# Two token routings: rows in memory order, a table of tokens by slot, and gathered blocks

## What was changed

Rows are stored to memory in token order, by plain DMAs, as soon as they are normalised. For each chunk DVE makes a one-hot matrix of the slot's place in its block (128 x 128) and a matrix that holds the token's lane and chunk number under its expert (and block); PE multiplies the two and sums over the chunks, which gives a table of tokens by slot. DVE turns the table into row numbers, and POOL gathers the experts' blocks from memory by them: 8 gathers in m0, 35 in m2. The scatters, the token column, the read-backs and one group of keep-busy matmuls are gone. The order of other work changes too: m0's weight folding stands behind the experts, the low parts of the whole expert's input are made by POOL instead of DVE, one set of keys is made by ACT instead of POOL, and m0's groups hold two experts instead of four.

```diff
+            def rows_away(name):                                   # SP
+                for t in range(B):
+                    sp.wait_ge(tok_ready, 4 * ROW_TURN[name] + t + 1)
+                    sp.wait_ge(tok_act, 4 * ROW_SCALE[name] + t + 1)
+                    sp.dma_start(row_d[name][t * S:(t + 1) * S, :].rearrange("(c p) d -> p c d", p=P), xs[:, C * t:C * t + C, :]).then_inc(rows_out, 16)
...
-                sp.wait_ge(sent, 16 * B * C * (1 if name == "m0" else 3))
-                for g in range(a["groups"]):
...
-                                 tok_d[name][rows, 0:D + 1].rearrange("(b p) d -> p b d", p=P)).then_inc(g_ld[g % 2], 16)
...
+            def invert_chunk(name, j, start, stop):                # PE
+                w = 2 * E * PLACED[name]["nb"]
+                return mm(ps[1][:, 0:w], rank_hot[:, j, :], named_of(name)[:, j, :, :].rearrange("p a b -> p (a b)"), start=start, stop=stop)
...
                 for t in range(B):
                     nxt = hidden(t + 1) if t + 1 < B else None
+                    if t == 0:
+                        invert_second()
                     results(t, units)
...
-                if name == "m0":
-                    mm(ps[2][:, 0:SLOTS], W("Dq"), V("sqT", 0, SLOTS), start=True, stop=True).then_inc(dq_mm, 1)
-                    pe.wait_ge(qblk_ready, 1)
-                    fold_weights()
...
-                pe.wait_ge(sent, 16 * (B * C if name == "m0" else 3 * B * C))
-                keep_busy(ps[7], BUSY // 2 + 2)
...
+                if name == "m0":                                   # behind the experts
+                    mm(ps[2][:, 0:SLOTS], W("Dq"), V("sqT", 0, SLOTS), start=True, stop=True).then_inc(dq_mm, 1)
+                    pe.wait_ge(qblk_ready, 1)
+                    fold_weights()
...
+            def keys_by_heads(name):                               # ACT, was POOL
...
+                for h in range(a["H"]):
+                    i = A(KB[name][:, :, a["nk"] * h:a["nk"] * (h + 1)], kts[:, :].rearrange("p (b k) -> p b k", b=B), ACT.Identity,
+                          scale=K(name + "_dim")[:, h:h + 1])
...
+            def places(name, counted, kk):                         # DVE, m2's branch
...
+                    link(v.tensor_reduce(position, g, AX.X, ALU.add))
+                    over, block = beyond[:, here, :], within[:, here, :]
+                    link(v.tensor_tensor(over, bc(position, [P, m, 6], [2]), bc(K("bound"), [P, m, 6], [1]), ALU.is_ge))
+                    link(v.tensor_tensor(block, over[:, :, 0:5], over[:, :, 1:6], ALU.subtract))
+                    link(v.tensor_reduce(have[:, kk], over[:, :, 1:6], AX.X, ALU.add))
+                    link(v.scalar_tensor_tensor(out=rank[:, kk], in0=have[:, kk], scalar=-float(P), in1=position, op0=ALU.mult, op1=ALU.add))
+                    v.tensor_scalar(by_lane[:, here, :], kept, K("lane"), None, ALU.mult)
+                    link(v.tensor_tensor(by_number[:, here, :], kept, number, ALU.mult))
...
+                    for o, w in ((lanes, by_lane), (numbers, by_number)):
+                        v.tensor_tensor(split_(o), bc(w[:, here, :], [P, m, E, nb_], [3]), bc(block, [P, m, E, nb_], [2]), ALU.mult)
+                v.tensor_tensor(rank_hot[:, kk, :], bc(ranks[:, :], [P, m, P], [1]), bc(rank[:, kk], [P, m, P], [2]), ALU.is_equal).then_inc(idx_ready, 1)
...
+            def rows_of(name):                                     # DVE: table to row numbers
+                dve.wait_ge(inv_mm, k + 1)
...
-            def send(name, j):                                     # POOL
-                g_.indirect_dma_start(out=tok_d[name], out_offset=bass.IndirectOffsetOnAxis(ap=to_slot[:, j:j + 1], axis=0),
...
+            def whole_low_of(t):                                   # POOL, was DVE
...
+            def gather(name, g):
+                for b in range(a["gb"]):
...
+                    g_.indirect_dma_start(out=fetched(name, g * a["gb"] + b), out_offset=None, in_=row_d[name],
+                                          in_offset=bass.IndirectOffsetOnAxis(ap=rows_at[:, at:at + 1], axis=0), bounds_check=B * S - 1,
+                                          oob_is_err=False).then_inc(g_ld[g], 16)
...
             def deliver(name, seen):
+                pool.wait_ge(rows_ready, seen + 1)
+                pool.wait_ge(rows_out, 16 * B * (seen + 1))
+                for g in range(a["groups"]):
+                    gather(name, g)
+                    if name == "m2" and g == 0:
+                        whole_low_of(B - 1)
```

More of the change, by code:

```diff
@@ L44 @@
 CAP2 += CAP2 % 2
-SKIP = 1e6
-PITCH = 144
+BIG_ROW = 1e6
 BIG = 1e30
@@ L106 @@
 BUSY = 14
+ROW_TURN = {"m0": sum(q[0] == "turn" for q in SEQ0) - 1, "m2": sum(q[0] == "turn" for q in SEQ0 + SEQ1 + SEQ2) - 1}
+ROW_SCALE = {"m0": sum(q[0] == "scale" for q in SEQ0) - 1, "m2": sum(q[0] == "scale" for q in SEQ0 + SEQ1 + SEQ2) - 1}
 WHOLE_TURN = sum(q[0] == "turn" for q in SEQ0 + SEQ1 + SEQ2) - 1
@@ L139 @@
         ("CBvb", 128), ("CBob", 128), ("Dob", 128), ("sw_b", 8)]
-CONSTS = [("ident", 128), ("tri", 128), ("ones", 128), ("first", 8), ("base0", 8), ("base2", 8), ("tokid", 16), ("pos", 5), ("chunk", C), ("parity", 2)]
+CONSTS = [("ident", 128), ("tri", 128), ("ones", 128), ("first", 8), ("number", 2 * B * C), ("lane", 1), ("bound", 6), ("chunk", C), ("parity", 2)]
 for _n, _a in ATT.items():
@@ L191, in constants @@
     out[:, slice(*CON_AT["first"])] = E - np.arange(E)
[L192 to L195, removed]
+    out[:, slice(*CON_AT["number"])] = 1 + np.arange(2 * B * C)
+    out[:, slice(*CON_AT["lane"])] = p[:, None]
+    out[:, slice(*CON_AT["bound"])] = P * np.arange(6) + 1
     out[:, slice(*CON_AT["parity"])] = p[:, None] // NK % 2 == np.arange(2)
@@ L221, in sb, with under @@
             return ctx.enter_context(nc.sbuf_tensor(name, shape, dt))
-        def under(name, shape):
-            with nc.sbuf_tensor(name, shape, F32R) as t:
+        def under(name, shape, dt=F32R):
+            with nc.sbuf_tensor(name, shape, dt) as t:
                 return t
@@ L243, in build @@
         bigR = under("bigR", [P, 4, B, S])
+        rank_hot = under("rank_hot", [P, 2 * B * C, P], BF16)
         big = sb("big", [P, 4, B, S])
@@ L272, in build @@
         kvR = under("kvR", [P, B, ATT["L3"]["R"]])
+        named = under("named", [P, 2 * B * C, 2, 5 * E], BF16)
+        named_first = under("named_first", [P, B * C, 2, E], BF16)
         kv = sb("kv", [P, NL0 + B * D])
@@ L330, in build @@
         wgt = sb("wgt", [P, 2 * B * C])
-        to_slot = sb("to_slot", [P, 2 * B * C], U32)
-        first_n = sb("first_n", [P, E])
-        dest_f = sb("dest_f", [P, 2, 5])
+        rows_at = sb("rows_at", [P, E + 5 * E], U32)
+        ranks = sb("ranks", [P, P], BF16)
+        rank = sb("rank", [P, 2 * B * C], BF16)
         dest = sb("dest", [P, 2 * E * 5], U32)
-        zero = sb("zero", [P, D + 1])
+        zero = sb("zero", [P, D])
         drop = sb("drop", [P, B * C])
@@ L339, in build @@
         qblk = sb("qblk", [P, SE, SLOTS])
+        qflat = qblk[:, :, :].rearrange("p a b -> p (a b)")
+        beyond = qflat[:, 0:96].rearrange("p (c b) -> p c b", b=6)
+        within = qflat[:, 96:176].rearrange("p (c b) -> p c b", b=5)
+        found, whose = qflat[:, 0:80], qflat[:, 80:240]
+        by_lane = kv[:, 1280:1408].rearrange("p (c e) -> p c e", e=E)
+        by_number = kv[:, 1408:1536].rearrange("p (c e) -> p c e", e=E)
         dqT = sb("dqT", [P, SLOTS])
@@ L356, in build, with fetched @@
         uu, gg, eu, eg, eb1, ebg = (flat[:, 4096 + 512 * j:4608 + 512 * j] for j in range(6))
-        xg = flat[:, 0:1290].rearrange("p (g n) -> p g n", g=2)
+        def fetched(name, q):
+            if name == "m0" or q >= 24:
+                at = D * q if name == "m0" else D * (q - 24) if q < 34 else 8192 - D
+                return flat[:, at:at + D]
+            return ring_flat[:, 4608 + D * q:4608 + D * (q + 1)]
         xgT = flat[:, 1290:2570].rearrange("p (g n) -> p g n", g=2)
@@ L364, in build @@
         ysb = qT[:, :, :].rearrange("p a b -> p (a b)")[:, 0:1280].rearrange("p (g n) -> p g n", g=2)
-        tok_d = {"m0": nc.dram_tensor("tok0", (E * CAP0, PITCH), F32, kind="Internal").ap(),
-                 "m2": nc.dram_tensor("tok2", (E * CAP2, PITCH), F32, kind="Internal").ap()}
+        row_d = {name: nc.dram_tensor(f"row_{name}", (B * S, D), F32, kind="Internal").ap() for name in ("m0", "m2")}
         res_d = {"m0": nc.dram_tensor("res0", (B * S, D), F32, kind="Internal").ap(),
@@ L383, in build @@
         zeroed, cleared = sem("zeroed"), sem("cleared")
-        idx_ready, sent = sem("idx_ready"), sem("sent")
-        g_ld = [sem("g_ld0"), sem("g_ld1")]
+        idx_ready, inv_mm, rows_ready, rows_out = sem("idx_ready"), sem("inv_mm"), sem("rows_ready"), sem("rows_out")
+        g_ld = [sem(f"g_ld{i}") for i in range(E - 1)]
         gT_m, gT_s = sem("gT_m"), sem("gT_s")
-        gy_mm, gy_sb = sem("gy_mm"), sem("gy_sb")
```

(134 more changed lines are left out.)

64 lines of the change are left out of this document (20 added, 44 removed).

## The computation

```python
logits = xf @ w_g                                   # xf: 2048 x 128, 8 experts
topv, topi = jax.lax.top_k(logits, 2)
capacity = int(2 * 1.25 * N / 8)                    # 640
mask = one_hot(swapaxes(topi, 0, 1), 8)
rank = cumsum(mask.reshape(2 * N, 8), axis=0).reshape(2, N, 8) - 1
mask = mask * (rank < capacity)                     # later tokens are dropped
...
exp_batches = einsum('nec,nd->ecd', sec_mask, xf)   # each expert's tokens
h = gelu(einsum('ecd,edh->ech', exp_batches, c_fc))
out = einsum('nec,ecd->nd', cb, einsum('ech,ehd->ecd', h, c_proj))
```

## Baseline

| | |
|---|---|
| time, median of 3 | 699.3 us (698.91 to 699.8) |
| the profiled execution | 695.35 us, span 693.5 us |
| PE busy | 525.2 us, 76% |
| DVE busy | 354.7 us, 51% |
| ACT busy | 225.4 us, 32% |
| POOL busy | 253.6 us, 37% |
| PE busy from 118 to 151 us (first routing) | 15.33 of 33 us, granted clock 0.50 |
| PE busy from 353 to 422 us (second routing) | 39.84 of 69 us, granted clock 0.68 |

### Its profile

How to read it: one execution, slowest core, us unless ns; L and a number is a source line. 1 busy time by engine, 2 the same in 40 slices (tenths; PEclk the granted TensorE clock), 3 DMA queues, 4 the chain that set the end, 5 groups by cost and what they waited for, 6 DMA issues and landing times.

```text
span 693.5 us, 8933 instructions
## 1 busy us (share of the span) xinstructions
PE 525.2 (76%) x3160; PEld 399.5 (58%) x3160; DVE 354.7 (51%) x1149; ACT 225.4 (32%) x435; POOL 253.6 (37%) x368
## 2 busy tenths in 40 slices
PE   4596984359488656796863398999359967999997
PEld 3343574338275333444652296999225356899997
DVE  5589158721487531289852014453286684333333
ACT  3531723004145410332330043332044334344441
POOL 5821957532326010283337702455356051000000
PEclk9788895559857987597555599999669966899999
DMA  9997000010530019700001111210350000000002
GB/s 298 326 249 232 29 1 1 28 36 19 188 113 1 0 31 272 238 6 0 1 22 60 50 39 40 67 57 35 93 157 1 1 0 1 1 1 1 1 0 61
DMA packets 63293, 47.85 MB, mean 69 GB/s; under 512 B 6314, under 2 KB 55110, under 8 KB 63121
## 3 DMA queue, kind: packets, MB, share of 16 engines
q1 hardware_dynamic: 59904, 41.55, 21.2%
q0 software_dynamic: 2912, 5.17, 2.1%
q10 hardware_dynamic: 432, 0.57, 0.3%
HBM read 34.75 MB, written 13.72 MB: 70 GB/s over the span
## 4 chain that ended last, share of the span: by engine, by line
PE 59%; DVE 22%; issue 5%; POOL 4%; DMA 4%; another core or an unknown queue 3%; ACT 2%; SPq 0%; ACTq 0%; DVEq 0%; POOLq 0%
PE ps L1063 9%; PE ps L1025 6%; PE ps L925 4%; PE ps L926 4%; PE ps L927 4%; DVE st L1381 3%; DVE rz L1468 3%; PE ps L611 3%; PE ps L722 2%; PE ps L950 2%; PE ps L655 2%; PE ps L623 2%; PE ps L665 2%; PE ps L788 2%
## 5 line engine op out<-in xcount | busy, mean ns | idle before, releaser
L1720 DVE SCALAR_TENSOR_TENSOR x<-ps,gate,x 128x128 f32<-128x128 f32 x128 | 36.0, 344 | 62.9 <-PE ps L1063 62.9
L1063 PEld LDWEIGHTS ps<-moe_w,big 128*128 128x128 f32 x512 | 63.3, 196 | 3.9 <-issue 1.6
L1063 PE MATMUL ps<-moe_w,big 128*128 128x128 f32 x512 | 63.7, 280 | 0.1
L2025 POOL DMA_INDIRECT res<-qT,dest x43 | 41.9, 974 | 59.2 <-DVE qT L1695 50.7
L1304 ACT ACTIVATE big<-ps,col 128x512 f32<-128x512 f32 x64 | 44.0, 688 | 59.1 <-PE ps L927 58.8
L1952 POOL DMA_INDIRECT tok<-r,to_slot x48 | 47.8, 996 | 31.9 <-DVE to_slot L1542 18.2
L1864 POOL TENSOR_SCALAR rstd<-mv 128x4 f32<-128x4 f32 x44 | 10.5, 239 | 124.4 <-DVE mv L1384 123.3
L611 PE MATMUL ps<-con,xn 128*128 128x128 f32 x128 | 31.2, 391 | 27.0 <-DVE xn L1397 20.2
L1239 ACT ACTIVATE xn<-x,negmean,rstd 128x128 f32<-128x128 f32 x48 | 21.1, 485 | 92.4 <-POOL negmean L1869 92.4
L1867 POOL TENSOR_TENSOR rstd<-rstd,half 128x4 f32<-128x4 f32 x44 | 46.0, 1045 | 0.0
L1025 PE MATMUL ps<-moe_w,big 128*128 128x128 f32 x344 | 42.9, 280 | 3.4 <-DVE qT L1695 2.2
(11 more groups left out here) (298 smaller groups left out, 1195.2 us busy)
## 6 DMA issues: line engine op xcount, KB each, us to landing
ring<-in_ew SPq DMA_DIRECT2D x21, 256.0 KB, 5.0
moe_w<-in_m0w SPq DMA_DIRECT2D x16, 256.0 KB, 6.3
moe_w<-in_m2w SPq DMA_DIRECT2D x16, 256.0 KB, 5.7
big<-res SPq DMA_DIRECT2D x12, 256.0 KB, 4.4
moe_w<-in_ew SPq DMA_DIRECT2D x11, 256.0 KB, 5.1
tok<-zero SPq DMA_DIRECT2D x1, 2580.0 KB, 20.7
ring<-in_ewg SPq DMA_DIRECT2D x9, 256.0 KB, 5.2
big<-tok SPq DMA_DIRECT2D x7, 322.5 KB, 3.2
```

The costliest lines, as they stand in the source:

```text
L1063: last = mm(ps[7 - i % 2][:, cols(c)], big[:, f, i % B, cols(c)], w[:, e, F + P * f:F + P * f + P], start=f == 0, stop=f == FC - 1)
L2025: g_.indirect_dma_start(out=res_d[name], out_offset=bass.IndirectOffsetOnAxis(ap=dest[:, at:at + 1], axis=0), in_=ysb[:, i % 2, cols(b)], ...
```

## Forecast, written ahead of the run

Both routings were taken as bound by a serial handover: POOL's scatters, SP's read-back, then PE's transposes. Net -6 us in the first routing and -16 us in the second gave 677 us, range 664 to 698.

## Measured

Run time went up by 2.8%.

The changed kernel took 719.16 us (median of 10 runs, 714.75 to 721.27) where the kernel before took 699.07 us (10 runs): a ratio of 1.0285, 95% interval 1.0257 to 1.0313. It is slower by about 20 us. In the profiled executions the span went from 693.5 to 717.5 us.

What follows compares the result with a forecast made beforehand.

Steps and rivals of the forecast that it cites:

- The first routing was to gain 6 us: First routing: transposes some 14 us earlier, less about 3 us of cold PE and 5 us of weight folding; net -6 us.
- its weight folding no longer hides: First routing: weight folding follows the experts instead of hiding behind the scatters, giving back 5 us.
- The first transposes, forecast for 140 us: First routing: table at about 135 us, first four blocks at 140, so transposes start some 14 us earlier.
- The 3 us of cold PE: First routing: about 3 us of the gain from earlier transposes is taken back by cold PE.
- The DVE index work of the second routing: Second routing: about 9.5 us of added index work on DVE replaces the 8.29 us hold.
- DVE's hold of 8.29 us: Second routing: DVE's wait of 8.29 us while the scatters run was to go.
- The 5 us estimated for the second choice: Second choice: an estimated 5 us more of gathers on POOL and small DVE operations.
- some 13.5 us of holds: Whole expert, second routing: PE's holds of 5.41, 5.35 us and a smaller one go, about 13.5 us.
- the read-back's 4.53 us and the keep-busy matmuls: Second routing, after the scatters: read-back's 4.53 us and keep-busy matmuls' 2 us go, since gathers run under the whole expert.
- the way to a slower kernel: Second routing: 35 back-to-back gathers, some 45 us, may hold PE's handshakes; experts from 428 us, about 703 us; slower 0.11.
- 3 us, counted for ACT's key copies: Second routing: ACT's 16 key copies give back 3 us of the gain.

## Review

### Why the prediction was wrong

The main cause of the measured outcome is that POOL's 35 gathers of the second routing, issued back to back, hold PE's results back, so that its experts start only when the run of gathers is over. The first transposes ran at 426.64 us, although the whole expert before them was over at 393.49 us. With these gathers replaced by as many plain reads of the same size, issued by SP in memory order, they ran at 392.10 us, and the kernel took 685.88 us where the kernel before took 694.12. The ratio to the kernel before fell from 1.0285 to 0.9888, about 28 us, more than the whole loss. The second cause is a slower expert loop: with it repaired and the hold left in, the ratio was 1.0055, about 16 us less. The forecast was 677 us, range 664 to 698; 719.16 us were measured. Point by point:

- The first routing was to gain 6 us, as its experts start earlier and its weight folding no longer hides. Right: the results of its experts are added to x from 177.42 us instead of 183.16 us, and up to the second routing's last router product the gain is 8.5 us. The first transposes, forecast for 140 us, ran at 142.80 us. The 3 us of cold PE in this sum were not measured by themselves.
- The DVE index work of the second routing was estimated to cost 9.5 us in the tiles. Right: from the last router product to the end of the last tile's index work it took 16.8 us where it had taken 6.0, and with DVE's hold of 8.29 us gone the whole expert starts 0.9 us later after that product. The 5 us estimated for the second choice are not in the forecast's sum. This work ran on DVE from 364.74 to 372.18 us, beside the whole expert's first products, and PE waited 0.87 us for its end.
- The whole expert was to lose some 13.5 us of holds, once POOL's scatters no longer ran beside it. Right, and more: from its first to its last product it went from 47.0 to 29.0 us.
- The step that failed is the next one: that the read-back's 4.53 us and the keep-busy matmuls "go too, since gathers run under the whole expert". The gathers start at 375.07 us and the last is issued at 420.77 us, while the whole expert ends at 393.49 us. They outlast it by 27 us, and through that time PE's handshakes (the signals by which the engines tell each other that a result is ready) all but stand still, as they had done beside the scatters. The wait ahead of the experts was forecast to vanish and grew from 4.1 to 33.2 us. The forecast had named this as the way to a slower kernel, at about 703 us with the experts starting no earlier than 428 us; it gave it too little chance, 0.11 for any slower kernel, though the trace before showed the same engine holding PE with the same kind of DMA. That start was close to the measured 426.64 us, and with the loop repaired and the hold left in, 1.0055 on 699.07 us is 703 us; that the measured time was 719.16 has the next reason.
- The expert loop was the second failure: it was taken as unchanged but for 3 us, counted for ACT's key copies. It went from 74.0 to 95.4 us. The diff moves the transposes of a block from one expert ahead to right before the result copies that wait behind them on DVE; an expert takes 10.96 us instead of 8.55. This line of the diff was not costed at all. With the old order of the transposes alone the loop took 82.1 us and the ratio was 1.0132. ACT's copies were mis-sized: with the keys back on POOL alone the profiled loop fell by 9.8 us (the ratio only by 0.0057, about 4 us, within its noise), and by 7.2 us (82.1 to 74.9) where the transposes had been put back already, with the ratio then at 1.0055.
- With the old order of the transposes, the keys on POOL and SP's plain reads in place of the gathers, the ratio was 0.9603, which on 699.07 us is 671 us, near the 677 us forecast. The gains in the sum were real; three costs were left out of it or set too low.

What stays open: by which path a run of indirect DMAs on POOL reaches PE. The records show PE's results arriving late at DVE, and PE itself slowing and stopping; whether its signals or its own execution is held cannot be told from them. A late fetch of PE's instructions is not seen: from 394 to 434 us the DMA records hold no packet of the instruction queues, and PE goes on at 426.64 us without one. Nor do the runs part the two properties of the gathers, that they are indirect and that POOL issues them: none issues plain DMAs from POOL. The Trainium skill, page "SBUF — State Buffer", section "Who interferes with whom", says "DMA never contends with a compute engine." SP's reads, which held nothing (first transposes at 392.10 us), agree with that; POOL's gathers do not fit it, since PE stood still for 27.8 us beside them, though by what path is not shown. The same skill's page "DMA: Bandwidth & Descriptors", section "SWDGE vs HWDGE vs iDMA", says that a core of GpSimd writes the descriptors of DMAs issued there in software; the runs set POOL's issue apart from the bytes, which is in keeping with it, and show no more of the mechanism.

### What to carry to other kernels

When the trace shows an engine's handshakes held beside a run of one kind of instruction, price a change that swaps in another run of that kind with the same hold, for as long as the run lasts, and ask what it outlasts. Let a long run of indirect DMAs on POOL end before another engine's results are needed. Cutting the run into groups took the hold away here, but the groups inside the loop cost more than that (ratio 1.0407), so where each group goes has to be priced too. In a software-pipelined loop (its stages work on different experts at the same time) a stage moved by one step is a change of its own: see which in-order queue its consumer then stands ahead of.

### What the runs showed of the hardware

How late a result of PE reached DVE depends on POOL's run of indirect DMAs. Two results come out of the whole expert's last 64 products. Counted from the start of these products, the copies of the two began after 3.77 and 7.35 us beside SP's reads, after 4.35 and 7.34 us with ten gathers in a row (the last of them over 3.4 us after that start), and after 7.29 and 38.43 us with 35. In the changed kernel the result copied at 383.04 us, after five gathers, came at once; the next was due at about 389.5 us by the 3.77 us beside SP's reads (an estimate) and came at 393.04 us. So the hold set in between the two. No fixed number of DMAs goes with it: in the kernel before a wait of 8.29 us on DVE began at 361.44 us, as POOL issued the fifth of its 32 scatters in a row, and waits of 5.41 and 5.35 us on PE followed.

The hold lets single results through. With the old order of the transposes and all 35 gathers, DVE copied results of PE at 415.09 and 419.27 us, while the last gather was issued at 421.72 us. While held, PE in the changed kernel still placed products 0.7 us or more apart from 393 to 399 us before it stopped.

DVE's largest one-hot comparison (128 x 2048, bfloat16) and a subtraction on POOL begin at almost the same moment, and which of them waits goes by which is first. The changed kernel, timeline of 358 to 374 us:

```profile
368.71 1.32 POOL L2017 TENSOR_TENSOR kr<-xT,qTR 128x512 fp32r<-128x512 f32 x1 [21.86 <-PE ps L962]
368.76 3.42 DVE L1608 TENSOR_TENSOR rank_hot<-ranks,rank 128x2048 bf16<-128x2048 bf16 x1
```

The kernel with the gathers in bursts, the same window:

```profile
369.10 2.29 DVE L1608 TENSOR_TENSOR rank_hot<-ranks,rank 128x2048 bf16<-128x2048 bf16 x1
369.14 3.40 POOL L2017 TENSOR_TENSOR kr<-xT,qTR 128x512 fp32r<-128x512 f32 x1 [21.97 <-PE ps L962]
```

In the changed kernel and all six runs the two go one of these ways: POOL first, 3.41 to 3.42 us on DVE (three times), or DVE first or level with it, 2.28 to 2.29 us on DVE and 3.26 to 3.47 us on POOL (four times). The Trainium skill, page "SBUF — State Buffer", section "Who interferes with whom", says that a VectorE instruction with two inputs in the on-chip memory contends with a GpSimd instruction that reads there. These seven executions agree with it.
